# Expert outputs scattered without adding and added after a read-back, with weight loads at other moments and from other queues

**Profiler page.** One profiled execution on the slowest core, in us unless ns is written; L12 is line 12 of the kernel. 1 busy time (PEld: TensorE's weight loads), 2 busy tenths in 40 slices (PEclk: granted clock), 3 DMA queues, 4 the chain that ended last, 5 costly groups with the idle time before them and its releaser, 6 DMA issues.

```text
span 677.5 us, 11784 instructions
## 1 busy us (share of the span) xinstructions
PE 569.2 (84%) x4060; PEld 470.7 (69%) x4060; DVE 266.1 (39%) x841; ACT 206.6 (30%) x470; POOL 191.9 (28%) x232
## 2 busy tenths in 40 slices
PE   2698999999769798999779798999999479859890
PEld 1585686877537798999737476677998337758880
DVE  4984225531411232333225455554453602224330
ACT  1011223223203433454426302323212204616460
POOL 6934115310052131111270440261000062413221
PEclk9866969996679988999979788999999679959796
DMA  9956934000016756111179500000000027553121
GB/s 219 244 208 208 311 126 105 0 1 1 26 44 166 200 137 151 26 11 11 12 188 235 132 2 1 0 1 1 1 2 1 26 60 188 133 115 66 16 22 36
DMA packets 25202, 58.18 MB, mean 86 GB/s; under 512 B 4200, under 2 KB 15993, under 8 KB 24025
## 3 DMA queue, kind: packets, MB, share of 16 engines
q0 software_dynamic: 10720, 33.28, 21.5%
q1 hardware_dynamic: 12560, 20.81, 10.5%
q10 hardware_dynamic: 1881, 3.54, 2.0%
HBM read 47.41 MB, written 10.96 MB: 86 GB/s over the span
## 4 chain that ended last, share of the span: by engine, by line
PE 56%; DMA 17%; issue 13%; DVE 8%; POOL 3%; ACT 2%; POOLq 0%; SPq 0%; DVEq 0%; ACTq 0%
DMA hd<-yo,rows 11%; PE PS L1324 9%; PE PS L1113 7%; PE PS L1333 5%; DMA bx<-xs 4%; PE PS L1448 3%; PE PS L1394 2%; DVE wc L687 2%; PE PS L1422 2%; PE PS L1527 2%; PE PS L1494 2%; PE PS L1137 2%; PE PS L1192 2%; PE PS L1182 2%; PE PS L1476 2%
## 5 line engine op out<-in xcount | busy, mean ns | idle before, releaser
L1113 PE MATMUL PS<-headsel,identb 128*128 128x504 bf16 x274 | 75.4, 443 | 27.4 <-issue 14.2
L412 POOL DMA_INDIRECT hd<-yo,rows x33 | 48.6, 1473 | 169.4 <-DVE yo L942 165.2
L1113 PEld LDWEIGHTS PS<-headsel,identb 128*128 128x128 bf16 x274 | 29.8, 111 | 70.7 <-issue 42.2
L595 ACT ACTIVATE sg<-PS 128x112 f32<-128x112 f32 x144 | 38.0, 264 | 112.1 <-PE PS L1324 111.9
L1324 PE MATMUL PS<-bxT,ring 96*128 96x112 f32 x528 | 62.0, 276 | 1.2 <-ACT bxT L584 0.7
L930 DVE TENSOR_TENSOR hT<-sg,PS 128x112 f32<-128x112 f32 x144 | 37.6, 270 | 64.1 <-ACT sg L595 62.2
L1324 PEld LDWEIGHTS PS<-bxT,ring 96*128 96x128 f32 x528 | 60.4, 192 | 3.0 <-issue 1.2
L1324 PEld LDWEIGHTS PS<-bxT,attw 96*128 96x128 f32 x360 | 44.8, 204 | 0.6 <-issue 0.5
L1324 PE MATMUL PS<-bxT,attw 96*128 96x112 f32 x360 | 45.0, 287 | 0.0
L1137 PE MATMUL PS<-wc,xw 120*96 120x193 f32 x96 | 27.2, 457 | 20.4 <-DVE wc L695 20.4
L595 ACT ACT_TABLE_LOAD x33 | 42.3, 1283 | 0.6
(11 more groups left out here) (266 smaller groups left out, 1063.8 us busy)
## 6 DMA issues: line engine op xcount, KB each, us to landing
xs<-zero SPq DMA_DIRECT2D x12, 392.0 KB, 13.9
ring<-in_wgu POOLq DMA_DIRECT2D x4, 1152.0 KB, 11.2
bx<-xs SPq DMA_DIRECT2D x48, 85.8 KB
ring<-in_wgu POOLq DMA_DIRECT2D x7, 576.0 KB, 7.4
w<-in_w SPq DMA_DIRECT2D x8, 450.0 KB, 15.0
tail<-in_wgu POOLq DMA_DIRECT2D x5, 576.0 KB, 10.1
attw<-in_posk SPq DMA_DIRECT2D x1, 2304.0 KB, 29.3
ring<-in_wd POOLq DMA_DIRECT2D x4, 576.0 KB, 12.5
```

The lines of the kernel that those rows point to most:

```text
L412: nc.gpsimd.indirect_dma_start(out=hd[L], out_offset=bass.IndirectOffsetOnAxis(ap=rows[:, 0:1], axis=0), in_=yo[:, :], in_offset=None, com ...
L595: nc.scalar.activation(sg[:, c, :], PS[:, GUB[c], 0:BS], ACT.Silu).then_inc(sem(p + "sg"), 1)
L1113: mm(PS[:, bank, 0:7 * GT], identb[:, :], headsel[:, 0:7, :], start=True, stop=True)
```

**Timings so far.**

| | before |
|---|---|
| Time, median of 3 runs | 681.4 us (676.37 to 681.88) |
| The profiled execution | 679.28 us |
| Span of its profile | 677.5 us |
| TensorE (PE) busy | 84% |
| VectorE, ScalarE, GpSimd busy | 39%, 30%, 28% |
| Chain that ended last: PE, DMA, issue | 56%, 17%, 13% |
| of it: transfer of `yo` to `hd` | 11% |
| of it: transfer of `xs` to `bx` | 4% |
| Blocks of both expert stages (transfers of `yo`) | 33 |
| `h` read back from `hd`, issue to landing | 2.5 us |
| Output written from `hd`, issue to landing | 3.7 us |

**Reference program.**

```python
# first layer; xf is (576, 192), E = 8, K = 2
top_logits, top_idx = jax.lax.top_k(logits, K)
top_w = jax.nn.softmax(top_logits, axis=-1).astype(x.dtype)
out = jnp.zeros_like(xf)
for e in range(E):
    w_e = jnp.sum(top_w * (top_idx == e), axis=-1)
    h = jax.nn.silu(xf @ Wg[e].T) * (xf @ Wu[e].T)
    out = out + h @ Wd[e].T * w_e[:, None]
...
h = h + _L0_attn_ref(_layernorm(h, axis=-1), ...)
h = h + _L0_ffn_ref(_layernorm(h, axis=-1), ...)
h = h + _L1_attn_ref(_layernorm(h, axis=-1), ...)
h = h + _L1_ffn_ref(_layernorm(h, axis=-1), ...)   # its experts: E = 16, 384 hidden
return h
```

**Change tried.** Each token's two expert outputs now go to rows of their own in `yk` (first choice: rows 0 to 575, second choice: 576 to 1151), written without adding. Padded rows get an index beyond the bounds and are not written. After the stage SyncE reads `yk` back into `yg`, and VectorE adds both parts to `h` in SBUF; the output is written from `h`. The copies of `h` to `hd` are gone.

Weights: experts 3 to 5 of the first stage are loaded by GpSimd's queue after the last position matmuls of attention (`oaT` and `of` lie elsewhere in SBUF for that). Experts 10 to 12 of the second stage are loaded by ScalarE's queue ahead of the router. Experts that reuse a slot are loaded by SyncE's queue when the slot's last block has left TensorE. The rows of a block are read two blocks to a transfer after the first two. The chains of VectorE share one semaphore.

```diff
-XB = (0, 16 * (MAXB[0] + 2))
+BIG = 1000000.0
+XB = (0, MAXB[0] + 2)
...
-        hd = [nc.dram_tensor(f"hd{L}", (TOK + BS, DIM), fp32, kind="Internal").ap() for L in range(2)]
+        yk = [nc.dram_tensor(f"yk{L}", (2 * TOK, DIM), fp32, kind="Internal").ap() for L in range(2)]
...
+        yg = bx[0:RT, 0:12, :].rearrange("p b d -> p (b d)")[:, 0:2 * NR * DIM]\
+            .rearrange("p (k g d) -> p k g d", k=2, g=NR)
...
-                for b in range(MAXB[L] + 2):
-                    sp.dma_start(bx[:, b, :], xs[L][b * BS:(b + 1) * BS, :]).then_inc(sem("m_x_in"), 16)
-                    sp.wait_ge(sem("m_x_in"), 16 * b + 16 + XB[L])
+                lo, sent = 0, 0
+                while lo < MAXB[L] + 2:
+                    n = 1 if lo < 2 else 2
+                    rows_ = xs[L][lo * BS:(lo + n) * BS, :].rearrange("(b p) d -> p b d", p=BS)
+                    sp.dma_start(bx[:, lo:lo + n, :], rows_).then_inc(sem("m_x_in"), 16)
+                    lo, sent = lo + n, sent + 1
+                    sp.wait_ge(sem("m_x_in"), 16 * sent + L * 16 * (2 + MAXB[0] // 2))
+                    sp.sem_inc(sem("m_x"), n)
+                for e in range(SLOTS[L], EX[L]):
+                    done = e - SLOTS[L] + 1
+                    sp.wait_ge(sem(p + "y_ps"), sp.value_load(firsti[0:1, done:done + 1], min_val=1,
+                                                              max_val=MAXB[L]))
+                    load_expert(sp, L, e)
                 blocks = sp.value_load(firsti[0:1, EX[L]:EX[L] + 1], min_val=1, max_val=MAXB[L])
                 sp.wait_ge(sem(p + "turn"), blocks * 2 + 1)
-
-            sp.wait_ge(sem("a_res"), NR + 1)
-            tokens = [hd[L][0:TOK, :].rearrange("(g p) d -> p g d", p=RT) for L in range(2)]
-            sp.dma_start(tokens[0], h[:, :, :]).then_inc(sem("hd_in"), 16)
-            experts_x(0)
-            for g in range(0, NR, 2):
-                sp.dma_start(h[:, g:g + 2, :], tokens[0][:, g:g + 2, :]).then_inc(sem(f"back{g // 2}"), 16)
-
-            sp.wait_ge(sem("b_h"), NR)
-            sp.dma_start(tokens[1], h[:, :, :]).then_inc(sem("hd_in"), 16)
-            experts_x(1)
-            sp.dma_start(out, hd[1][0:TOK, :]).then_inc(sem("out_done"), 16)
-            sp.wait_ge(sem("out_done"), 16)
+                for g in range(0, NR, 2):
+                    for k in range(2):
+                        rows_ = yk[L][k * TOK:(k + 1) * TOK, :].rearrange("(g p) d -> p g d", p=RT)
+                        sp.dma_start(yg[:, k, g:g + 2, :], rows_[:, g:g + 2, :]).then_inc(sem(f"back{g // 2}"), 16)
+
+            experts_x(0)
+            experts_x(1)
+            for g in range(0, NR, 2):
+                sp.wait_ge(sem("m1_res"), g + 2)
+                sp.dma_start(out[:, g:g + 2, :], h[:, g:g + 2, :]).then_inc(sem("out_done"), 16)
+            sp.wait_ge(sem("out_done"), 16 * NR // 2)
...
+            pool.wait_ge(sem("a_pos2"), 4)
+            for e in range(EARLY[0], SLOTS[0]):
+                load_expert(pool, 0, e)
...
-                pool.wait_ge(sem("m_x_in"), 32 + XB[L])
-                pool.wait_ge(sem("hd_in"), 48 + 16 * L)
-                for e in range(EARLY[L], SLOTS[L]):
-                    load_expert(pool, L, e)
-
-                def add_rows(lo, hi):
-
-                    with pool.Fori(lo, hi) as b:
-                        pool.wait_ge(sem(p + "y"), b + 1)
-                        pool.sem_inc(sem(p + "turn"), 1)
-                        nc.gpsimd.indirect_dma_start(
-                            out=hd[L], out_offset=bass.IndirectOffsetOnAxis(ap=rows[:, 0:1], axis=0),
-                            in_=yo[:, :], in_offset=None, compute_op=ALU.add).then_inc(sem(p + "added"), 16)
-                        pool.wait_ge(sem(p + "added"), b * 16 + 16)
-                        pool.sem_inc(sem(p + "turn"), 1)
-
-                again = EX[L] - SLOTS[L]
-                mid = pool.value_load(firsti[0:1, again:again + 1], min_val=1, max_val=MAXB[L])
                 blocks = pool.value_load(firsti[0:1, EX[L]:EX[L] + 1], min_val=1, max_val=MAXB[L])
                 pool.sem_inc(sem(p + "turn"), 1)
-                add_rows(0, mid)
-                for e in range(SLOTS[L], EX[L]):
-                    load_expert(pool, L, e)
-                add_rows(mid, blocks)
+                with pool.Fori(0, blocks) as b:
+                    pool.wait_ge(sem(p + "y"), b + 1)
+                    pool.sem_inc(sem(p + "turn"), 1)
+                    nc.gpsimd.indirect_dma_start(
+                        out=yk[L], out_offset=bass.IndirectOffsetOnAxis(ap=rows[:, 0:1], axis=0),
+                        in_=yo[:, :], in_offset=None, bounds_check=2 * TOK - 1, oob_is_err=False)\
+                        .then_inc(sem(p + "added"), 16)
+                    pool.wait_ge(sem(p + "added"), b * 16 + 16)
+                    pool.sem_inc(sem(p + "turn"), 1)
...
+            for e in range(EARLY[1], SLOTS[1]):
+                load_expert(act, 1, e)
             experts_act(1)
...
-                if L == 0:
-                    for g in range(NR):
-                        dve.wait_ge(sem(f"back{g // 2}"), 16)
+                for g in range(0, NR, 2):
+                    dve.wait_ge(sem(f"back{g // 2}"), 32 * (L + 1))
+                    for k in range(2):
+                        nc.vector.tensor_tensor(h[:, g:g + 2, :], h[:, g:g + 2, :], yg[:, k, g:g + 2, :], ALU.add)\
+                            .then_inc(sem(p + "res"), 1)
+                        dve.wait_ge(sem(p + "res"), g + k + 1)
+                    if L == 0:
                         stat(3, h, g)
+                        stat(3, h, g + 1)
```

More of the change, by code:

```diff
@@ L107, in tower @@
         tok1 = cst[0:RT, 752:758]
-        dump = cst[0:BS, 758:759]
         before = cst[0:RT, 480:480 + (E1 + 1) * E1].rearrange("p (a b) -> p a b", b=E1)
@@ L175, in tower @@
         a_stack = ExitStack()
+        oaT = stage_sb(a_stack, "oaT", [128, NJ, TOK])
+        of = stage_sb(a_stack, "of", [64, NJ, TOK])
         qT = stage_sb(a_stack, "qT", [128, NJ, TOK])
@@ L179, in tower @@
         va = stage_sb(a_stack, "va", [GT, NG, NH, 32])
-        oaT = stage_sb(a_stack, "oaT", [128, NJ, TOK])
-        of = stage_sb(a_stack, "of", [64, NJ, TOK])
         a_q = stage_sb(a_stack, "a_q", [128, 2, NJ, GT])
@@ L268, in expert_slot @@
                     raw[:, 4 * F:n].rearrange("p (c d) -> p c d", d=DIM))
+        EX, HC = (E0, E1), (F0 // 128, F1 // 128)
+        RW = (rw0, rw1)
         def weights_in(L, e):
-            s, S = e % SLOTS[L], SLOTS[0]
-            if L == 0:
[L274 to L277, removed]
+            s = e % SLOTS[L]
+            if e >= SLOTS[L]:
+                return f"w_again{s}", 32 * (L + 1 if s < E0 - SLOTS[0] else 1)
+            if L == 1 and e >= EARLY[1]:
+                return f"w_late{e - EARLY[1]}", 32
+            return f"w_in{s}", 32 * (1 + (L == 1 and s < SLOTS[0]))
         def load_expert(eng, L, e):
             gu, dn = expert_slot(L, e % SLOTS[L])
[L282 to L286, removed]
+            name, _ = weights_in(L, e)
+            eng.dma_start(gu, ins[f"wgu{L}"][e]).then_inc(sem(name), 16)
+            eng.dma_start(dn, ins[f"wd{L}"][e]).then_inc(sem(name), 16)
         @block.sync
@@ L301, in _ @@
                     sp.dma_start(flat, zero[:, :]).then_inc(sem("xs_zero"), 16)
-                sp.dma_start(hd[L][TOK:TOK + BS, :], zero[0:BS, 0:DIM]).then_inc(sem("hd_in"), 16)
             def experts_x(L):
@@ L400, in experts_dma @@
                             in_=(y, rn)[L][:, g, :], in_offset=None).then_inc(sem("m_sent"), 16)
-                pool.wait_ge(sem("m_x_in"), 32 + XB[L])
-                pool.wait_ge(sem("hd_in"), 48 + 16 * L)
-                for e in range(EARLY[L], SLOTS[L]):
-                    load_expert(pool, L, e)
-                def add_rows(lo, hi):
-                    with pool.Fori(lo, hi) as b:
-                        pool.wait_ge(sem(p + "y"), b + 1)
-                        pool.sem_inc(sem(p + "turn"), 1)
-                        nc.gpsimd.indirect_dma_start(
-                            out=hd[L], out_offset=bass.IndirectOffsetOnAxis(ap=rows[:, 0:1], axis=0),
-                            in_=yo[:, :], in_offset=None, compute_op=ALU.add).then_inc(sem(p + "added"), 16)
-                        pool.wait_ge(sem(p + "added"), b * 16 + 16)
-                        pool.sem_inc(sem(p + "turn"), 1)
-                again = EX[L] - SLOTS[L]
-                mid = pool.value_load(firsti[0:1, again:again + 1], min_val=1, max_val=MAXB[L])
                 blocks = pool.value_load(firsti[0:1, EX[L]:EX[L] + 1], min_val=1, max_val=MAXB[L])
                 pool.sem_inc(sem(p + "turn"), 1)
-                add_rows(0, mid)
-                for e in range(SLOTS[L], EX[L]):
-                    load_expert(pool, L, e)
-                add_rows(mid, blocks)
+                with pool.Fori(0, blocks) as b:
[7 more added lines that the diff above has]
```

(73 more changed lines are left out.)

**Outcome.** The kernel now needs 4.3% less time.

| | before | changed |
|---|---|---|
| Median of all executions | 681.15 us (676.37 to 681.88) | 649.67 us (647.35 to 656.67) |
| Ratio | | 0.957, 95% interval 0.948 to 0.966 |
| Span of the profile | 677.5 us | 654.9 us |
| TensorE busy | 84% | 87% |
| GpSimd busy | 28% | 25% |

The profiled execution of the changed kernel, 656.67 us, was the slowest of its four. Its span is 22.6 us shorter than that of before; the medians differ by 31.5 us. The two expert stages give 10.9 + 15.5 = 26.4 us in the traces; 2.5 us went the other way ahead of the first stage, 0.9 us between the stages and 0.4 us at the end. The 2.5 us are not shown to be a cost of the early weight loads: in five traces of kernels with these loads early, the first output of the first stage started between 217.6 and 222.1 us.

A forecast was written before the change was run, and what follows sets the result against it. TensorE should set the pace in both expert stages, with transfers interrupting it. First stage -10, second -20 and read-back +5 sum to -25, from 681.4 to about 656 us, range 643 to 670.

The forecast's parts named there:

- -10 (first expert stage): First expert stage: with weights of experts 3 to 5 loaded during the end of attention, it ends some 10 us earlier.
- -20 (second): Second expert stage: without adding, 18 steps of 4.2 us plus some 4 us lost replace 100 us; 20 us off.
- +5 (read-back): Reading outputs back and adding twice: 1 to 2 us after the first stage, 3 to 4 us at the end.
- the two mechanisms: Expert stages: earlier weight loads spare TensorE interruptions in the first; scatter without adding lets TensorE set the second's step.
- 6 us for the first stall: First expert stage: 40 gate and up matmuls short as weights of experts 3 to 5 flow, about 6 us.
- The turn without the addition: Second expert stage: the chain of output, issue and landing falls to about 3.9 us.
- TensorE's step: Second expert stage: TensorE's own 4.2 us a block sets the step; 18 steps make 76 us.
- some 4 us lost to reloads that still share the DMA engines: Second expert stage: reloads sharing the DMA engines cost some 4 us on top of 76 us.
- a landing of about 2.5 us and the adds: Kernel end: nothing hides the read-back's landing of about 2.5 us and the adds, 3 to 4 us.
- The slower outcome that was weighed, 690 us: Whole kernel: bounds-checked scatter as slow as the add, reloads collide, early weights disturb attention; about 690 us, slower by over 1% 0.03.

**Why the prediction was right, and where it was not.**

The prediction was 656 us, from -10 (first expert stage), -20 (second) and +5 (read-back). The measured median was 649.67 us, against 681.15 before. The direction and the two mechanisms in the main were right, and the time lay in the range; two terms of the sum were mis-sized, in opposite directions.

**The main cause of the measured gain** is that the output transfer no longer adds. With the addition alone put back into the changed kernel it took 669.64 us beside 650.72 us, 18.9 us of the 25.4 us between changed and before on that chip; 14.3 us of it are in the second expert stage. One turn of the single output buffer (result scaled, GpSimd issues, transfer lands, next result scaled) takes 4.97 us with the addition and 3.88 us without; TensorE's own step in the second stage is 4.06 us. So the addition set the step in the second stage wherever nothing else held the transfer up longer, and without it TensorE does, except while rows or weights are in flight. The moved weight loads are the smaller part: with all of them put back the kernel took 660.71 us, 10.0 us more. The other edits (rows read two blocks to a transfer, one semaphore for VectorE, no copies of `h` in memory) were not put back alone. The two parts together (28.9 us) exceed the whole gain of 25.4 us. Both lengthen the same turn, so a stall may be paid once for the two; the intervals are wide enough that the 3.5 us of overlap is not a measured size by itself. In the traces of the first stage 11.4 us return with the loads back and 4.4 with the addition back, while the kernel before, which has both, lies only 10.9 us above the changed one.

**First expert stage, predicted to end 10 us earlier:** it took 10.9 us less from its first output to its last and ended 8.4 us earlier. The prediction put the gain down to first loads and reloads in about equal parts. With the first loads alone put back the stage took 7.0 us longer, with the reloads alone back in GpSimd's queue 2.0 us, with both 11.4 us. The first loads are the larger part in whichever order they are counted. The prediction counted missing gate and up matmuls from 55 in 8 us, where the changed kernel runs at 48; that its 6 us for the first stall came near is in part luck. It did not say what TensorE waited for. With the first loads alone put back, the output of block 0 was issued behind 5.2 MB of weights, landed after 15.37 us and held the one output buffer. In the kernel before, two causes ended within 0.6 us of each other: this landing, 13.9 us there, and two reads of rows, 13.47 and 8.66 us, that passed beside the weights.

**Second expert stage, predicted 20 us shorter:** 15.5 us. The turn without the addition (predicted 3.9 us, measured 3.88) and TensorE's step (4.2 predicted, 4.06 measured) were right. The term that was mis-sized is "some 4 us lost to reloads that still share the DMA engines": without the reloads the stage took 71.2 us instead of 79.6 and 80.3, so they cost 8.4 to 9.1 us. They are issued at 587.46 us, and one output beside them landed in 6.19 us (8.71 us in the changed kernel's second trace), where a turn with more than about 2.4 us of landing is longer than TensorE's step. The prediction also had no term for what followed: TensorE had waited (it was busy for 4.22 of the 6 us from 582), and later, for 5 us from 598, its granted clock was 0.50, so that 24 gate and up matmuls took 5.09 us instead of 2.83. Without reloads the clock stayed at 1.00. The landings of 2.82 to 3.79 us earlier in the stage are not the reloads' doing: without reloads they took 2.85 to 3.60 us, beside the reads of rows. Moving the reloads to SyncE's queue, and with it to a later moment, took off 3.7 to 4.4 us only; the 8.4 to 9.1 us are what they still cost there.

**Read-back, predicted 5 us in all:** 0.4 us at the end and about 0.2 us after the first stage (from the last output to the transposes for the next projection 15.7 us before, 15.9 us after). At the end the prediction counted a landing of about 2.5 us and the adds, 3 to 4 us in all; the chain has a read-back of 2.85 us and four adds of 0.56 us. It left out what goes away in exchange: the last scatter lands about 1 us sooner (2.29 against 3.28 us at the end of the first stage), and the output, which left in one piece in 3.7 us, leaves in three pieces of 1.9 us, two of them under the adds of the others. The end of the changed kernel, in its chain:

```profile
643.68 2.14 DMA yk<-yo,rows
...
647.25 2.85 DMA bx<-yk
...
650.19 0.56 DVE h L951
```

After the first stage the chain goes from the read-back straight into the filler matmuls (9.17 us from 333.73), and the adds run under them, as forecast.

These two errors cancel, which is luck: 4.5 us too much for the second stage, about 4.4 too much given back. The sum of the traces' terms is then -10.9 - 15.5 + 0.6 = -25.8 us, near the -25 forecast and near the 25.4 us between the medians when both were measured again, but not near the 31.5 us of the first measurement. What made up the other 6 us is open: mean granted clocks were 0.872 in the trace of the kernel before and 0.881 to 0.896 in the changed kernel's executions, which points to the clock without showing it. The slower outcome that was weighed, 690 us, needed the scatter with bounds check to be as slow as the adding one; it took 942 ns on GpSimd against 1468 and landed 1 us sooner.

**What to carry to other kernels.**

Where one buffer goes out and may be refilled only after the transfer has landed, add up the whole turn (compute, issue, landing, signal) and compare it with the busiest engine's step. Some 1 us more of landing was worth nothing in the blocks of the first stage that took 7.5 us each on TensorE, and 14 us in the second, where it put the turn over TensorE's step for most of 18 blocks. Adding in memory with the scatter is paid for at each block, and an addition from SBUF once at the end cost almost nothing here. Large loads belong in a quiet stretch ahead of the stage, and in another queue than the small transfers that somebody waits for. Check afterwards how long the small ones take while the large ones pass, and look up when each large one is issued before a long landing is put down to it: here the first long landings came beside reads of rows, some 20 us ahead of the reloads.

**What the runs showed of the hardware.**

In the second layer's linear attention the same instructions got different granted clocks in different executions, which made 4.4 us. Changed kernel, TensorE only (window, length, busy with matmuls, granted clock, DMA share, GB/s):

```profile
362.00:372.00 10.00, 6.38 (x48) 0.89 1.02 253
372.00:382.00 10.00, 9.31 (x34) 0.50 0.07 21
382.00:392.00 10.00, 10.00 (x79) 0.76 0.01 2
```

The variant with the addition put back, the same code:

```profile
363.00:373.00 10.00, 6.38 (x42) 0.95 1.03 250
373.00:383.00 10.00, 9.22 (x72) 0.88 0.14 39
383.00:393.00 10.00, 10.00 (x89) 1.00 0.01 2
```

TensorE did the same 6.38 us of work in the first window of both, and in both the clock fell to the lower level (0.50 of full speed, 1.2 of 2.4 GHz) after a wait, in which TensorE was busy for at most 0.27 of 3 us. In the changed kernel it stayed there through the next ten microseconds, for 34 matmuls, where the variant was back at full speed after some 3 us and did 72. From the filler matmuls ahead of this attention to those behind it, 333.73 to 413.17 and 334.55 to 409.55, that makes 79.4 against 75.0 us. Over whole executions of the changed kernel, mean clocks of 0.881, 0.888, 0.896 and 0.895 went with 656.67, 651.18, 648.17 and 647.35 us. This is why the stages, and not the spans, are compared above, though the stages hold such stretches too (0.50 behind the long landing of the second stage), and why two medians 3 us apart settled nothing. What holds the clock down for longer in one execution than in the other was not found out.

What a small transfer pays beside large ones: the scatter of one block's output landed in 2.1 to 2.4 us with little else in flight, in 6.19 to 9.0 us (the longest of each trace's stage) beside reloads from SyncE's queue, and in 10.24 to 12.21 us behind the same reloads in its own queue; with addition, beside reloads from SyncE's queue, it took 7.23 and 12.53 us.
